# Summing a short convolution in the PSUM bank of its in-projection, and reading u and z from their banks

**Profiler page.** How to read it: one execution, slowest core, us unless ns; L and a number is a source line. 1 busy time by engine, 2 the same in 40 slices (tenths; PEclk the granted TensorE clock), 3 DMA queues, 4 the chain that set the end, 5 groups by cost and what they waited for, 6 DMA issues and landing times.

```text
span 1182.9 us, 10823 instructions
## 1 busy us (share of the span) xinstructions
PE 993.1 (84%) x2394; PEld 434.4 (37%) x2400; DVE 970.1 (82%) x1247; ACT 405.7 (34%) x661; POOL 651.9 (55%) x530
## 2 busy tenths in 40 slices
PE   8656476777988997966988996978899999999997
PEld 5223122433333433532333442533333336444443
DVE  5699999899999989789999989789999986344333
ACT  3544354152433652152533652053333321111111
POOL 0288589366857877256857876349888860000000
PEclk9878799988989998998999998999999999999999
DMA  4111111232444452433534542334555432344342
GB/s 149 55 45 54 35 62 56 55 121 88 127 112 133 129 162 70 128 95 96 136 102 121 150 140 94 94 89 151 147 155 166 150 123 85 125 134 126 122 128 67
DMA packets 84496, 129.44 MB, mean 109 GB/s; under 512 B 11740, under 2 KB 32860, under 8 KB 84324
## 3 DMA queue, kind: packets, MB, share of 16 engines
q1 hardware_dynamic: 84144, 128.41, 36.3%
q10 hardware_dynamic: 308, 0.54, 0.2%
HBM read 126.01 MB, written 2.90 MB: 109 GB/s over the span
## 4 chain that ended last, share of the span: by engine, by line
DVE 36%; PE 30%; issue 10%; ACT 2%; DVEq 1%; ACTq 0%
DVE states L883 10%; PE bank L1183 9%; PE bank L1172 8%; DVE d_bu L868 8%; PE bank L1161 7%; DVE inter L910 4%; DVE bank L900 3%; DVE act L891 3%; DVE tmp_a L813 2%; PE bank L1219 2%; ACT bank L577 1%; PE bank L1132 1%; DVE z_gate L791 1%; DVE dt L849 1%; PE bank L1156 1%
## 5 line engine op out<-in xcount | busy, mean ns | idle before, releaser
L459 POOL TENSOR_TENSOR prod<-states,c_repl 128x512 f32<-128x512 f32 x256 | 352.8, 1384 | 239.2 <-DVE states L883 238.4
L1172 PE MATMUL bank<-h_moe,w_gu 128*128 128x512 f32 x512 | 271.6, 657 | 82.5 <-DVE bank L900 82.3
L883 DVE TENSOR_TENSOR_SCAN states<-bank,carry,d_bu 128x512 f32<-128x512 f32 x248 | 313.3, 1277 | 28.7 <-DVE d_bu L868 14.0
L577 ACT ACTIVATE bank<-dt,a_neg 128x512 f32<-128x512 f32 x256 | 176.0, 690 | 425.8 <-DVE states L883 425.5
L468 POOL TENSOR_TENSOR y<-y,prod 128x512 f32<-128x512 f32 x192 | 252.2, 1314 | 17.3 <-ACT y L641 1.5
L1161 PE MATMUL bank<-h_moe,w_gu 128*128 128x512 f32 x512 | 244.5, 600 | 9.6 <-issue 5.6
L1183 PE MATMUL bank<-inter,w_down 128*128 128x512 f32 (+1 forms) x528 | 248.3, 593 | 1.4 <-DVE inter L910 1.4
L1172 PEld LDWEIGHTS bank<-h_moe,w_gu 128*128 128x128 f32 x512 | 98.2, 202 | 234.8 <-DVE bank L900 135.1
L591 ACT ACTIVATE act<-bank 128x512 f32<-128x512 f32 x132 | 77.1, 584 | 229.6 <-PE bank L1161 206.9
L900 DVE TENSOR_TENSOR bank<-act,bank 128x512 f32<-128x512 f32 x132 | 91.9, 696 | 70.1 <-PE bank L1172 59.9
L1161 PEld LDWEIGHTS bank<-h_moe,w_gu 128*128 128x128 f32 x512 | 95.9, 195 | 142.2 <-issue 123.8
(11 more groups left out here) (130 smaller groups left out, 672.7 us busy)
## 6 DMA issues: line engine op xcount, KB each, us to landing
w_gu<-pair_w SPq DMA_DIRECT2D x132, 256.0 KB, 2.7
w_rep<-w_scratch SPq DMA_DIRECT2D x264, 128.0 KB, 3.0
w_down<-pair_w SPq DMA_DIRECT2D x132, 128.0 KB, 2.5
b_rep<-bc_scratch SPq DMA_DIRECT2D x64, 256.0 KB, 4.0
c_repl<-bc_scratch SPq DMA_DIRECT2D x64, 256.0 KB, 4.4
x_tok<-x_in SPq DMA_DIRECT2D x4, 512.0 KB, 3.4
out_dram<-x_mid SPq DMA_DIRECT2D x4, 512.0 KB, 3.1
w_in<-in_proj SPq DMA_DIRECT2D x1, 1024.0 KB, 6.1
```

Source lines behind the costliest of these rows:

```text
L459: nc.gpsimd.tensor_tensor(prod[:, r, e, :], states[:, hf, d, :], c_repl[:, hf, :], ALU.mult).then_inc(prod_done[hf], 1)
L577: nc.scalar.activation(da_bank(p, i, e)[:], dt[p % 2][:, d, :], ACT.Exp, scale=a_neg[:, d, bass.ds(i * HALVES + c // 2, 1)]).then_inc(da_r ...
L883: v.tensor_tensor_scan(states[:, hf, d, :], da_bank(p, i, e)[:], d_input[:, e, :], carry[:, d, bass.ds(i * HALVES + hf, 1)], ALU.mult, ALU ...
L1172: last = mm(up_ps[:], w_gu[:, s, k * 2 * P + P:(k + 1) * 2 * P], h_moe[:, k, :], start=(k == 0), stop=(k == KH - 1))
```

**Starting point.**

- time, median of 3: 1186.01 us
- the profiled execution's time, and its span: 1185.05 us, 1182.9 us
- TensorE matmul busy: 993.1 us (84%)
- VectorE busy: 970.1 us (82%)
- GpSimd busy: 651.9 us (55%)
- ScalarE busy: 405.7 us (34%)
- chain that ended last, by engine: VectorE 36%, TensorE 30%, issue 10%, ScalarE 2%

**Computes.**

```python
h = layernorm(x) * (1 + ca) + sa                 # x: 2048 x 256
u, gate = split(h @ in_proj_w.T)                 # 512 channels each
u = silu(conv1d(u, conv_w, taps=4) + conv_b)     # depthwise, causal
dt_r, B, C = split(u @ x_proj_w.T)
dt = softplus(dt_r @ dt_proj_w.T + dt_proj_b)
state = exp(dt * A) * state + dt * u * B         # for each of 16 states
y = (sum over states of state * C + u * D) * silu(gate)
x = x + ga * (y @ out_proj_w.T)
x = x + gb * moe(layernorm(x) * (1 + cb) + sb)   # top 8 of 64 experts, and a shared one
```

**Patch.** ScalarE copies the raw row of u to `u_raw` first, and then writes the last tap with its bias over the bank itself; VectorE adds the three other taps to the bank, ScalarE takes the tanh from it, and VectorE multiplies the tanh (in `tmp_b`) by the bank into `u`. For z the copy by ScalarE is left out, and VectorE multiplies the tanh straight by the bank into `z_gate`, in slots 1 to 4 of a pass and not 5 to 8. A bank is free for the next in-projection only when u, or z, has been made from it. So the pieces of chunks 1 to 3 are spread over two slots each, while those of chunk 0 keep one slot each.

```diff
+        def conv_slots(c, b):
+            return (8 + b, 9 + b, 10 + b, 11 + b, 12 + b) if c == 0 else \
+                (8 + 2 * b, 9 + 2 * b, 9 + 2 * b, 10 + 2 * b, 10 + 2 * b)
...
 # ScalarE, z
-                    nc.scalar.activation(z_gate[:, b, :], piece_bank(index)[:], ACT.Copy).then_inc(z_ready, 1)
                     nc.scalar.activation(tmp_c[:, b, :], piece_bank(index)[:], ACT.Tanh, scale=0.5) \
-                        .then_inc(piece_read, 1)
+                        .then_inc(z_ready, 1)
...
 # ScalarE, u
+                    if k == tanh_slot:
+                        sca.wait_ge(conv_ready, c * DB + b + 1)
+                        nc.scalar.activation(tmp_b[:, b, :], ps[:], ACT.Tanh).then_inc(u_th_ready, 1)
...
+                    if k == tap_slot:
+                        sca.wait_ge(piece_ready, first + KH + b + 1)
+                        sca.wait_ge(hist_saved, c + 1)
+                        nc.scalar.activation(u_raw[:, b, TAPS - 1:], ps[:], ACT.Copy).then_inc(u_raw_ready, 1)
+                        sca.wait_ge(u_raw_ready, c * DB + b + 1)
+                        nc.scalar.activation(ps[:], ps[:], ACT.Identity, bias=b_conv[:, b:b + 1],
+                                             scale=w_conv[:, b, TAPS - 1:TAPS]).then_inc(tap_ready, 1)
-                    nc.scalar.activation(tmp_a[:, b, :], piece_bank(index)[:], ACT.Identity,
-                                         bias=b_conv[:, b:b + 1], scale=w_conv[:, b, TAPS - 1:TAPS]) \
-                        .then_inc(tap_ready, 1)
-                    nc.scalar.activation(u_raw[:, b, TAPS - 1:], piece_bank(index)[:], ACT.Copy) \
-                        .then_inc(piece_read, 1)
...
 # VectorE, z
-                if 5 <= k < 5 + DB:
-                    b = k - 5
-                    dve.wait_ge(piece_read, p * ROUND + PIECES + b + 1)
-                    v.scalar_tensor_tensor(z_gate[:, b, :], tmp_c[:, b, :], 1.0, z_gate[:, b, :],
-                                           ALU.add, ALU.mult).then_inc(z_done, 1)
+                if 1 <= k < 1 + DB:
+                    b = k - 1
+                    dve.wait_ge(z_ready, p * DB + b + 1)
+                    v.scalar_tensor_tensor(z_gate[:, b, :], tmp_c[:, b, :], 1.0,
+                                           piece_bank(p * ROUND + PIECES + b)[:], ALU.add, ALU.mult) \
+                        .then_inc(z_read, 1)
...
 # VectorE, u: in a slot the multiplication comes before the taps
+                    if k == u_slot:
+                        dve.wait_ge(u_th_ready, c * DB + b + 1)
+                        v.scalar_tensor_tensor(u[:, b, :], tmp_b[:, b, :], 1.0, ps[:], ALU.add, ALU.mult) \
+                            .then_inc(u_ready, 1)
...
+                    if k == conv_slot:
+                        dve.wait_ge(tap_ready, c * DB + b + 1)
+                        for tap in range(TAPS - 1):
+                            ins = v.scalar_tensor_tensor(ps[:], u_raw[:, b, tap:tap + T], w_conv[:, b, tap:tap + 1],
+                                                         ps[:], ALU.mult, ALU.add)
-                        ins = v.scalar_tensor_tensor(tmp_a[:, b, :], u_raw[:, b, tap:tap + T],
-                                                     w_conv[:, b, tap:tap + 1], tmp_a[:, b, :],
-                                                     ALU.mult, ALU.add)
...
 # TensorE, before an in-projection
-                if index > 1:
-                    pe.wait_ge(piece_read, index - pieces_in_flight(index))
+                done = index - pieces_in_flight(index)
+                if done <= 0:
+                    return
+                c, last = divmod(done - 1, ROUND)
+                if KH <= last < KH + DB:
+                    pe.wait_ge(u_ready, c * DB + last - KH + 1)
+                elif last >= PIECES:
+                    pe.wait_ge(z_read, c * DB + last - PIECES + 1)
+                else:
+                    pe.wait_ge(piece_read, reads(done))
```

More of the change, by code:

```diff
@@ L183, in piece_bank, with reads @@
             return bank[4] if index % ROUND >= PIECES and index % 2 else bank[7]
+        def reads(done):
+            c, rest = divmod(done, ROUND)
+            return c * (PIECES - DB) + min(rest, KH) + max(min(rest, PIECES) - KH - DB, 0)
         def pieces_in_flight(index):
@@ L215, in adaln_mamba_moe @@
         z_ready = sem("z_ready")
-        z_done = sem("z_done")
+        z_read = sem("z_read")
         hist_saved = sem("hist_saved")
+        u_raw_ready = sem("u_raw_ready")
         tap_ready = sem("tap_ready")
@@ L329, in write_bc @@
             def write_bc(c):
-                sp.wait_ge(piece_read, c * ROUND + PIECES)
+                sp.wait_ge(piece_read, reads(c * ROUND + PIECES))
                 sp.dma_start(bc_dram[c % 2], bc_low[:]).then_inc(bc_written, 16)
@@ L515, in gate_piece @@
                     sca.wait_ge(piece_ready, index + 1)
-                    nc.scalar.activation(z_gate[:, b, :], piece_bank(index)[:], ACT.Copy).then_inc(z_ready, 1)
                     nc.scalar.activation(tmp_c[:, b, :], piece_bank(index)[:], ACT.Tanh, scale=0.5) \
-                        .then_inc(piece_read, 1)
+                        .then_inc(z_ready, 1)
             def pre_piece(c, k):
                 first = c * ROUND
+                for b in range(DB):
+                    _, tap_slot, _, tanh_slot, _ = conv_slots(c, b)
+                    ps = piece_bank(first + KH + b)
+                    if k == tanh_slot:
+                        sca.wait_ge(conv_ready, c * DB + b + 1)
+                        nc.scalar.activation(tmp_b[:, b, :], ps[:], ACT.Tanh).then_inc(u_th_ready, 1)
+                for b in range(DB):
+                    _, tap_slot, _, tanh_slot, _ = conv_slots(c, b)
+                    ps = piece_bank(first + KH + b)
+                    if k == tap_slot:
[5 more added lines that the diff above has]
+                                             scale=w_conv[:, b, TAPS - 1:TAPS]).then_inc(tap_ready, 1)
                 if 6 <= k < 6 + KH:
@@ L566, in pre_piece @@
                             .then_inc(log_ready, 1)
[L567 to L570, removed]
             def decay(p, i, c, e):
@@ L806, in pre_piece @@
                     norm_apply(x, xn_ready)
[L807 to L812, removed]
-                        ins = v.scalar_tensor_tensor(tmp_a[:, b, :], u_raw[:, b, tap:tap + T],
-                                                     w_conv[:, b, tap:tap + 1], tmp_a[:, b, :],
-                                                     ALU.mult, ALU.add)
[L816 to L825, removed]
+                for b in range(DB):
+                    _, _, conv_slot, _, u_slot = conv_slots(c, b)
+                    ps = piece_bank(c * ROUND + KH + b)
+                    if k == u_slot:
+                        dve.wait_ge(u_th_ready, c * DB + b + 1)
+                        v.scalar_tensor_tensor(u[:, b, :], tmp_b[:, b, :], 1.0, ps[:], ALU.add, ALU.mult) \
+                            .then_inc(u_ready, 1)
+                for b in range(DB):
+                    _, _, conv_slot, _, u_slot = conv_slots(c, b)
+                    ps = piece_bank(c * ROUND + KH + b)
+                    if k == conv_slot:
[3 more added lines that the diff above has]
+                                                         ps[:], ALU.mult, ALU.add)
+                            if tap < TAPS - 2:
+                                pre_step(ins)
+                                pre_sync()
+                            else:
+                                ins.then_inc(conv_ready, 1)
                 series, at = (tmp_c, 24) if c == 0 else (tmp_a, 26)
@@ L1119, in pre_piece @@
                     last.then_inc(piece_ready, 1)
[L1120 to L1125, removed]
+                for b in range(DB):
+                    if k == conv_slots(c, b)[0]:
+                        if b == 0:
+                            pe.wait_ge(piece_read, reads(first + KH))
+                            pe.wait_ge(conv_in, 16 * 3)
+                        in_proj_piece(first + KH + b, b)
+                if k in (17, 23):
                     index = first + (KH + DB if k == 17 else PIECES - 1)
@@ L1137, in pre_piece @@
                     piece_free(index)
-                    pe.wait_ge(piece_read, first + KH + DB + 1)
+                    pe.wait_ge(piece_read, reads(first + KH + DB + 1))
                     mm(piece_bank(index)[:], w_dt[:, b * P:(b + 1) * P], dt_low[:], start=True, stop=True) \
@@ L1291, in piece @@
                             if scan:
-                                pe.wait_ge(piece_read, p * ROUND + PIECES + DB)
+                                pe.wait_ge(z_read, (p + 1) * DB)
                             open_sums(out_ps)
```

**After the run.** The edit saved 1.5% of the run time.

The kernel with the change takes 1167.81 us (1167.68 to 1168.28, four runs), against 1186.55 us before: a ratio of 0.9847, 95% interval 0.9834 to 0.986, or 18 to 19 us less: small, but well outside the interval. The forecast was 1162 us, in a range of 1149 to 1177.

A forecast was written before the change was run, and what follows sets the result against it. The prediction took VectorE to set the pace in passes 0 to 3. Of 37 us saved there, some 30 would reach the end, against 6 us lost in chunk 0, from 1186.55 us: forecast 1162 us, range 1149 to 1177.

The forecast's parts named there:

- The start: Chunk 0: third and fourth in-projections wait for products of u because two banks are held; 6 us lost, with nothing hiding them.
- VectorE's saving: Chunks 1 to 3's taps save about 20 us, u 5 and z 12: 37 us of VectorE.
- The means that it named: Expert products with one operand in PSUM average 670 and 696 ns, said to hold with GpSimd busy or not.
- How much of it reaches the end: Passes 0 to 3: some 30 of VectorE's 37 us arrive, except where TensorE or GpSimd take over.
- The strongest way to the other side: Chunks 2 and 3: single bank delays TensorE's next expert pair, some 4 us in eight rounds; 1188 us, slower given 0.04.

**Why the prediction was right, with two terms off.**

**Main cause.** The change makes the kernel 18 to 19 us faster (1186.55 to 1167.81 us), because VectorE's 80 instructions of the convolution, u and z read one operand from PSUM instead of both from SBUF and take 36.0 us less, in passes where VectorE sets the pace. From the scan's first product to the end the kernel became 34.5 us shorter. The start, all that comes before that product, grew by 17.3 us and took half of it back, because the third and fourth in-projection of the first 512 positions (chunk 0) have to wait for a bank. The 16 copies that ScalarE no longer makes were not tried by themselves; in the trace before, no engine waited for one.

**VectorE's saving: right.** The prediction counted 20 us for the taps of the convolution, 5 for the products that make u and 12 for those of z; measured are 19.0, 5.1 and 11.9. It took 0.72 us for a tap and 0.68 us for a product from expert products that read one operand in PSUM, and held that these do not care whether GpSimd is busy. The means that it named do not show that, but the trace does: the product on line L900 takes 695 to 698 ns in the passes with a scan and 696 to 698 ns in the last pass, where GpSimd is idle. The reason that it gave, GpSimd using SBUF at the same time, can be seen in the trace of the kernel before. The first taps in pass 1 beside GpSimd's instructions, each engine by order of time:

```profile
320.90 1.27 POOL L459 TENSOR_TENSOR prod<-states,c_repl 128x512 f32<-128x512 f32 x1
322.12 0.65 POOL L463 COPY carry<-states 128x4 f32 x1
322.73 1.26 POOL L468 TENSOR_TENSOR y<-y,prod 128x512 f32<-128x512 f32 x1
...
321.23 1.48 DVE L813 SCALAR_TENSOR_TENSOR tmp_a<-u_raw,w_conv,tmp_a 128x512 f32<-128x512 f32 x1
...
322.75 1.79 DVE L813 SCALAR_TENSOR_TENSOR tmp_a<-u_raw,w_conv,tmp_a 128x512 f32<-128x512 f32 x1
```

GpSimd's product ends at 322.17 us, and the tap that began inside it ends 0.54 us later; GpSimd's next sum ends at 323.99 us, and the next tap 0.55 us later. The third tap, with GpSimd idle, takes 0.753 us. Over the kernel before, the taps of chunk 0, made while GpSimd is idle, take 745 to 752 ns, and those of the other chunks 1282 ns on average (46.16 us for 36); on a bank all take 725 to 757 ns. So PSUM is not faster; it only keeps out of GpSimd's way. GpSimd waited as well: its small copy between the two takes 0.65 us, until the first tap is done, where half of its kind take under 0.2 us. With the change GpSimd's copies of `carry` fell from 25.1 to 18.2 us and its sums from 252.2 to 245.7 us. The Trainium skill, "SBUF — State Buffer", section "Who interferes with whom", says that a VectorE instruction with two SBUF inputs contends with a GpSimd instruction that reads SBUF, and one with at most one such input, outside the 2-port modes, does not; the trace agrees, 1282 against 753 ns.

With the new places of the work alone, and both operands left in SBUF, the kernel took 1187.65 us (ratio 1.002 to the kernel before) and a tap 1153 ns. So the places are not what gained.

**How much of it reaches the end: undersized.** The prediction let some 30 of 37 us through; 34.5 of 36.0 came. In passes 0 to 2 the stretch up to the gating that closes the scan shrank by 12.1, 11.3 and 11.7 us where VectorE's instructions shrank by 11.4, 11.2 and 11.2. TensorE and GpSimd, which were expected to take over in part, did not there. In the last scan pass, which has z alone, 1.1 of 2.4 us arrived, and the stretch from there to the end was 1.7 us longer; what took this is not shown. With z alone changed, the kernel took 1177.52 us against 1185.34 before, so 7.8 of VectorE's 12.0 us came through (9.1 by the profiled executions).

**The start: mis-sized.** The prediction named the right wait, two banks held until their block of u is made, but counted 6 us; it cost 17.3. With four banks for these four blocks and all else as changed, the kernel took 1152.76 us and the scan's first product came at 58.8 us instead of 73.5 (56.2 before the change). What the sum left out is TensorE's clock: it was 1.00 up to the first wait of 4.9 us and 0.57 in the in-projection behind it, which took 3.47 us; with matmuls on zeros in the two waits it took 1.98 us, the first product came 8.7 us sooner, and the kernel took 1158.96 us. The lower clock also made late what stands behind the waiting in-projections in TensorE's list: the modulation, which ran beside the taps before (over at 27.2 us), ended at 44.9 us, and the x-projection behind it started 3.2 us after the last u. With the zeros in the waits the modulation was over before the last u, so its place in the list costs nothing at the full clock. And the rounds by themselves were counted too low: with the zeros, the last u, counted from the first in-projection, still came 7.4 us later than before the change, and not 6. The Trainium skill, "TensorE: Matmul & The Clock Gate", section "HAM oscillation — how this bites in real kernels", tells of waits between short bursts of matmuls that put the clock back to its lower level each time; the trace agrees, 0.57 behind a wait of 4.9 us.

**The strongest way to the other side: did not happen.** It was that the single bank of chunks 2 and 3 makes TensorE late with the next expert pair, by some 4 us in each of eight rounds. By order of time, two in-projections of chunk 2 in the kernel after:

```profile
325.97 1.98 PE L1121 MATMUL bank<-h_attn,w_in 128*128 128x512 f32 x4 [0.38 <-DVE u L824]
...
340.16 1.98 PE L1121 MATMUL bank<-h_attn,w_in 128*128 128x512 f32 x4 [0.38 <-DVE u L824]
```

TensorE waits 0.38 us for u there, and not 4 us. Behind the start all its waits in front of in-projections for u come to 2.3 us and those for z to 3.6 us, the longest 2.4 us; its waits in the expert pairs for VectorE's product (line L900 before, L913 after) fell from 82.3 to 57.7 us. That the two slots for each block are what left it the time was not tried by a run with one slot.

The two errors went opposite ways: 4.5 us more came through from the passes, and 11.3 us more was lost at the start. Together they make 6.8 us, where the time came out 5.8 us above the forecast. Either error alone would have stayed inside the range, but that the forecast itself lay so near is partly luck.

**What to carry to other kernels.**

An instruction of VectorE that reads two SBUF operands while GpSimd works is worth listing with its shortest and longest time: 745 to 2715 ns here was the sign that it waited for GpSimd, and one operand in PSUM brought all to 757 ns or less. A bank that is worked on in place is held longer, so the same change needs more banks or more distance where nothing runs beside it: four banks instead of two at the start were worth another 15 us. When a wait is put in front of matmuls, count the clock for everything behind it in that engine's list, and not only the length of the round; here an expected 6 us became 17.3, of which matmuls on zeros in the waits gave back 8.7.

**What the runs showed of the hardware that was not expected.**

How long an instruction of VectorE with two SBUF operands takes hangs on its place in the schedule too: with the slots moved and nothing else, a product of z fell from 1411 to 956 ns and one of u rose from 1006 to 1327 ns, and VectorE's busy time was 970.3 us, against 970.1. A wait of 4.9 us was enough for the granted clock to be 0.57 in the in-projection behind it, and matmuls on zeros in the wait were enough to keep it at 1.00 for the two in-projections and the modulation. Behind the modulation it fell all the same, with no such wait: 0.56 from 37.7 to 41.5 us, so that the x-projection took 5.40 us. Before the change the x-projection followed the modulation too, and there the clock stayed at 1.00.
